# Four of every eight output-projection heads as split fp32r products, and the router's second choice moved into the score loop

## The chip, the cores and the metric

One core of a Trainium2 chip runs the whole program. The metric is the device time of one execution in microseconds (us); the profile is one more execution, recorded by the hardware profiler. The engines are TensorE (PE; its weight loads are listed apart as PEld), VectorE (DVE), ScalarE (ACT), GpSimd (POOL) and SyncE (SP, which here only issues DMAs).

## The reference, cut to what matters

The input `x` holds 128 sequences of 64 tokens of width 128. A transformer block (self-attention, cross-attention to a context of 64 tokens, a gated MLP; each behind a layer norm that a condition modulates) is added to `x`, and then a mixture of eight experts of which each token uses two:

```python
def mha(xq, ctx, wq, wk, wv, wo, bo):            # 16 heads of 64
    q, k, v = xq @ wq, ctx @ wk, ctx @ wv
    attn = softmax(einsum("bhqd,bhkd->bhqk", q, k) / sqrt(64))
    return concat_heads(einsum("bhqk,bhkd->bhqd", attn, v)) @ wo + bo
...
q, k, v = split(hidden @ wqkv.T, 3)              # the router
attn = softmax(q[..., :, None] * k[..., None, :])
logits = einsum("bsej,bsj->bse", attn, v)
top_logits, idx = top_k(logits, 2)
```

All inputs, weights and results are float32.

## The kernel before, in words

**Folding.** In the setup the kernel multiplies the weights of a head together once: `M` = wq·wk (used to make the "keys" of a head from the normed input) and `V` = wv·wo, a 128x128 matrix for each head. So a head's attention output is `V` applied to the attention-weighted input, and the eight heads of a group add up in one PSUM bank, `psO`.

**Two ways to multiply in float32.** An fp32 matmul is used as it is (L761, two records for each instruction in the trace). Or an operand is split into a rounded part of type fp32r (hi) and the rest (lo), and `mm3` (L269 to L273) adds three fp32r products, lo·hi, hi·lo and hi·hi. The keys, the gated MLP and the router use `mm3`, the projection with `V` uses plain fp32.

**Tiling.** The 8192 tokens are cut into 16 chunks of 512 tokens (`NC`), each of four tiles of 128. A round `i` has four slots `u`: attention 1 heads 0 to 7 and 8 to 15 (u = 0, 1) for chunk i, attention 2 likewise (u = 2, 3) for chunk i-1. The other stages of a chunk lie in later slots of the same loop: layer norms, MLP (up-projections in u = 2 and u = 3), router. Each engine has its own function `slot(i, u)`, and the order of its instructions there is written out by hand; a `wait_ge` on a semaphore holds the engine's whole queue. An engine's stages that belong to other chunks hang in a tuple `hooks`, as (place h, lag, function): they come at place h of the slot's second loop, for chunk i-lag.

**A slot** has two loops. In the score loop (p = 0 to 3, the tiles) PE transposes the probabilities of the slot before (`turn`), multiplies them with the input (`weigh`), and makes this slot's scores (`scores`); ACT copies the weighted input of the slot before from PSUM to `tt` (`weigh_hi`, two copies for each tile) after it has taken the exponentials of the tile before (`exp`); DVE takes maxima and subtracts them (`peak`, L1331 and L1334) and, from p = 2, adds up the exponentials (`total`, L1339 and L1341); POOL multiplies by the reciprocal sums (`prob`, L1781). In the key loop (h = 0 to 8) PE makes the keys of head h for the next slot (`next_key`, L272 through `mm3`), places stages of other chunks, and applies `V` to head h-2 of the slot before (`project`, L761); heads 6 and 7 come after the loop. ACT copies the keys from PSUM (`keys_hi`).

**What a bank waits for.** The first key of u = 3 goes to a PSUM bank that the weighted input of tile 2 used, so PE waits there until ACT has copied both halves of tile 2 to `tt` (`t_free`, in `next_key`). On ACT these copies stand behind the exponentials of tile 2, and these behind DVE's second `peak` instruction of tile 2.

**The router** of chunk i-3: `router_qk`, `router_sub`, `router_mul` and `router_out` on POOL (u = 1 and u = 2), sums and the dot product on DVE (`router_sum`, `router_dot` in u = 2). The first choice, `top_first` (L1478 to L1482), ends DVE's slot u = 2. The second choice, `top_second` (L1489, then L1478 to L1482), and `counts` (L1493, L1494, three times L1501) stand at h = 0 and h = 1 of the key loop of u = 3. Each of these is a chain of small instructions, every one of which waits for the one before (`rstep`). PE's `place` in u = 3 needs the counts.

**The next chunk's layer norm**, `ln1` on DVE in u = 2 (four times L1365, four times L1382, L1385), is transposed by PE at h = 6 of that slot (`ln_turn`).

Of the kernel before, what the change touches and what calls it, by code (L numbers as in the profile page):

```python
# [13 lines left out]
P = 128  # L14
# [3 lines left out]
def pixart_block_moe(nc, t_in, out):  # L18
# [25 lines left out]
    SCALE = float(DH) ** -0.5  # L44
    UNITS = 2 * H // HG
# [29 lines left out]
    with ctx:  # L75
# [45 lines left out]
        tb1 = sb("tb1", [1, E, CT * (GROUPS[0][1] - GROUPS[0][0]) // P])  # L121
        tb2 = sb("tb2", [1, 2, TMX, E])
        tb3 = sb("tb3", [1, 4, TMX])

        with ExitStack() as phase_a:
# [3 lines left out]
            M0, V0 = sa("M0", [P, 2, H, D], F32R), sa("V0", [P, H, D])  # L129
# [4 lines left out]
            M1, V1 = sa("M1", [P, 2, H, D], F32R), sa("V1", [P, H, D])  # L134
            Mw, Vw = [M0, M1], [V0, V1]
# [6 lines left out]
            with ExitStack() as working:  # L142
# [22 lines left out]
                sm = sw("sm", [P, NT, HG])  # L165
            with ExitStack() as staging:
# [16 lines left out]
        with ExitStack() as phase_b:  # L183
# [3 lines left out]
            skip = sbb("skip", [P, 4096 + 2048 + 2048 + 1024 + 64 + 32])  # L187
# [37 lines left out]
        t_done, tt_done = sem("t_done"), sem("tt_done")  # L225
        k_done, kp_done = sem("k_done"), sem("kp_done")
# [18 lines left out]
        rt_tot, rt_mul, rt_dotted, rt_rec, rt_done = sem("rt_tot"), sem("rt_mul"), sem("rt_dotted"), sem("rt_rec"), sem("rt_done")  # L245
# [6 lines left out]
        st_rows, st_pad, st_dm = sem("st_rows"), sem("st_pad"), sem("st_dm")  # L252
# [9 lines left out]
        cb_sum, cb_done = sem("cb_sum"), sem("cb_done")  # L262
# [164 lines left out]
        def _(sp):  # L427
# [195 lines left out]
            sp.wait_ge(st_rows, 16 * 2 * NT * NC)  # L623
# [25 lines left out]
        def _(pe):  # L649
# [100 lines left out]
            def project(i, u, h):  # L750
# [4 lines left out]
                if h == 0 and g == 0:  # L755
# [278 lines left out]
        def _(act):  # L1034
# [8 lines left out]
            def setup_copy(n, tile):  # L1043
# [934 lines left out]
```

## Time and profile before

| what | us |
|---|---|
| median of 3 runs | 2206.98 |
| lowest and highest of them | 2206.38, 2214.72 |
| the profiled execution: its time | 2212.4 |
| the profiled execution: its span, first to last instruction | 2209.6 |

The span has 16 rounds that overlap at their ends, a setup of some 50 us ahead of them, and a stage of expert tiles behind. The times of rows in a timeline are microseconds from the span's start. A row of a timeline gives its start, how long it took, engine, line, operation, output and inputs, shapes, how many instructions it merges, and in brackets how long the engine had been idle and what ended that. The records of matmuls overlap (their ends are modelled), so a matmul's cost is read from start to start.

### The profile page before, as it was taken

The page shows a single profiled execution, that of the slowest core. Times are in us where ns is not written, and L with a number is a line of the kernel's source. Part 1 is how long each engine was busy: PE and PEld are TensorE (multiplying, and loading weights), DVE is VectorE, ACT ScalarE, POOL GpSimd, SP SyncE. Part 2 cuts the span into 40 slices and gives each one's busy share as a digit, 9 for nine tenths or more (in the row PEclk, how much of TensorE's full clock was granted, in tenths as well). Part 3 has the DMA queues.
Part 4 walks back from the last instruction along what each step waited for, and adds up shares of the span by engine and source line. Part 5 has one row for each costly group of instructions (what it writes and reads, how often), then busy time and mean ns, then how long its engine had stood idle before and what let it go on. Part 6 is the DMA issues. An engine that isn't in the chain of part 4 may idle for free. (4 is left out here: it accounts for less than half of the span.)

```text
span 2209.6 us, 37960 instructions
## 1 busy us (share of the span) xinstructions
PE 2089.6 (95%) x11004; PEld 1331.7 (60%) x11004; DVE 1282.8 (58%) x3373; ACT 1386.6 (63%) x2629; POOL 825.2 (37%) x1022
## 2 busy tenths in 40 slices
PE   6899999999999999999999999999999797898896
PEld 5455555555555555555555555555555466788896
DVE  4454656565656565666666565656654644455465
ACT  3566666676667576767675767666666556565564
POOL 1222323434343433342424333333323443556553
PEclk9999999999999999999999999999999799999998
DMA  4111111111111212112111111211114111112256
GB/s 128 44 34 33 48 34 49 48 49 44 48 43 50 57 37 57 43 49 53 38 53 43 49 50 45 57 44 48 39 34 122 44 47 44 53 51 62 58 180 204
DMA packets 134432, 127.73 MB, mean 58 GB/s; under 512 B 14649, under 2 KB 108377, under 8 KB 134298
## 3 DMA queue, kind: packets, MB, share of 16 engines
q1 hardware_dynamic: 125018, 108.03, 17.8%
q0 software_dynamic: 9280, 18.28, 2.5%
q8 instruction: 40, 0.66, 0.1%
q14 instruction: 94, 0.77, 0.1%
HBM read 86.63 MB, written 40.67 MB: 58 GB/s over the span
## 5 line engine op out<-in xcount | busy, mean ns | idle before, releaser
L1781 POOL TENSOR_TENSOR pr<-pr,sm 128x512 f32<-128x512 f32 x256 | 263.9, 1045 | 810.5 <-DVE sm L1341 810.5
L761 PE MATMUL ps<-tt,V 128*128 128x512 f32 x1024 | 503.1, 595 | 3.9 <-ACT tt L1036 3.9
L1036 ACT ACTIVATE kp<-ps 128x512 f32<-128x512 f32 x512 | 294.0, 599 | 199.9 <-PE ps L272 186.7
L1331 DVE TENSOR_REDUCE mx<-ps 128x8 f32<-128x512 f32 x256 | 176.8, 691 | 347.1 <-PE ps L718 347.1
L1036 ACT ACTIVATE tt<-ps 128x512 f32<-128x512 f32 x512 | 275.1, 590 | 43.0 <-PE ps L748 42.7
L718 PE MATMUL ps<-kp,hf 128*64 128x256 f32 x2048 | 279.2, 394 | 14.3 <-DVE pr L1334 11.2
L272 PE MATMUL ps<-cT,M 128*128 128x512 f32 x768 | 267.9, 472 | 0.0
L272 PE MATMUL ps<-hk,M 128*128 128x512 f32 x768 | 250.0, 449 | 1.9 <-DVE hk L1390 1.9
L718 PEld LDWEIGHTS ps<-kp,hf 128*64 128x64 f32 x2048 | 125.5, 137 | 205.5 <-DVE pr L1334 141.1
L1036 ACT ACTIVATE pt<-ps 128x512 f32<-128x512 f32 x256 | 153.4, 599 | 150.9 <-PE ps L730 146.2
L863 PE MATMUL ps<-xT,wt 128*128 128x128 f32 (+1 forms) x1728 | 225.5, 282 | 18.5 <-DVE ux L1596 7.7
L761 PEld LDWEIGHTS ps<-tt,V 128*128 128x128 f32 x1024 | 183.4, 190 | 94.8 <-issue 68.0
L863 PEld LDWEIGHTS ps<-xT,wt 128*128 128x128 f32 (+1 forms) x1728 | 206.8, 188 | 27.1 <-issue 20.9
L272 PEld LDWEIGHTS ps<-cT,M 128*128 128x128 f32 x768 | 142.9, 190 | 108.5 <-issue 66.3
L272 PEld LDWEIGHTS ps<-hk,M 128*128 128x128 f32 x768 | 142.7, 191 | 88.3 <-issue 50.8
L1064 ACT ACTIVATE pr<-pr 128x512 f32<-128x512 f32 x256 | 161.8, 632 | 52.6 <-DVE pr L1334 51.0
L1334 DVE TENSOR_TENSOR pr<-ps,mx 128x512 f32<-128x512 f32 x256 | 177.0, 691 | 8.7
L730 PEld LDWEIGHTS ps<-ident,pr 128*128 128x128 f32 x1024 | 113.7, 141 | 110.1 <-issue 79.9
L1596 DVE TENSOR_TENSOR ux<-ps,sl 128x384 f32<-128x384 f32 x144 | 80.0, 556 | 170.9 <-ACT sl L1198 133.6
L1339 DVE TENSOR_REDUCE sm<-pr 128x8 f32<-128x512 f32 x256 | 169.1, 661 | 1.0
L1887 POOL DMA_INDIRECT y_s<-yo,tg x144 | 146.2, 1015 | 61.8 <-POOL tg L1883 35.6
L730 PE MATMUL ps<-ident,pr 128*128 128x128 f32 x1024 | 164.1, 283 | 4.0 <-ACT kp L1036 2.0
(219 smaller groups left out, 3037.9 us busy)
## 6 DMA issues: line engine op xcount, KB each, us to landing
mod<-emb_s SPq DMA_DIRECT2D x96, 256.0 KB, 4.4
xr<-rows_s SPq DMA_DIRECT2D x144, 66.0 KB
cb<-y_s SPq DMA_DIRECT2D x32, 256.0 KB
x_in<-in_x_dram SPq DMA_DIRECT2D x16, 256.0 KB, 4.4
xn_s<-x_in SPq DMA_DIRECT2D x16, 256.0 KB, 2.0
res<-xn_s SPq DMA_DIRECT2D x16, 256.0 KB, 2.8
c_in<-in_ctx_dram SPq DMA_DIRECT2D x16, 256.0 KB, 4.8
y_s<-res SPq DMA_DIRECT2D x16, 256.0 KB, 2.1
```

Source lines behind the costliest of these rows:

```text
L272: mm = nc.tensor.matmul(ps, w(i), m(j), start=(first and n == 0), stop=(last and n == 2))
L718: mm = nc.tensor.matmul(psS[p % 2][64 * j:64 * j + 64, :].rearrange("p (h s k) -> p h s k", h=HH, s=2)[:, :, s, :], hf[u // 2][:, cols], k ...
L730: mm = nc.tensor.transpose(psT[:, k * P:(k + 1) * P], pr[:, p, k * P:(k + 1) * P], ident[:])
L761: mm = nc.tensor.matmul(psO[:], Vw[a][:, g * HG + head_at(h), :], tt[:, h, :], start=(g == 0 and h == 0), stop=(g == 1 and h == HG - 1))
L863: mm = nc.tensor.matmul(bank[0:w, k * P:(k + 1) * P], wt[:, r % 2, at + k * P:at + k * P + w], xT[:, r % 2, :], start=True, stop=True)
L1036: return nc.scalar.activation(o, i, ACT.Copy)
L1064: nc.scalar.activation(pr[:, p, :], pr[:, p, :], ACT.Exp, scale=SCALE).then_inc(exp_done, 1)
L1331: nc.vector.tensor_reduce(mx[:, p % 2, :], heads(psS[p % 2][:]), AX_X, ALU.max).then_inc(max_done, 1)
L1334: tensor(heads(pr[:, p, :]), heads(psS[p % 2][:]), mx[:, p % 2, :].unsqueeze(2).broadcast_to([P, HG, 64]), ALU.subtract).then_inc(sub_done, 1)
L1339: nc.vector.tensor_reduce(sm[:, p, :], heads(pr[:, p, :]), AX_X, ALU.add).then_inc(sum_done, 1)
L1781: tensor(v, v, sm[:, p, :].unsqueeze(2).broadcast_to([P, HG, 64]), ALU.mult).then_inc(prob_done, 1)
L1887: nc.gpsimd.indirect_dma_start(y2_s, bass.IndirectOffsetOnAxis(ap=tg[:, r:r + 1], axis=0), yo[:, r, :], None, bounds_check=bound, oob_is_e ...
```

## The change

Each projection of eight heads is cut in two. Heads 0 to 3 stay plain fp32. Heads 4 to 7 become three fp32r products: their `V` is split in the setup (`V0r`, `V1r`), and their rows of `tt` are split in each slot. Tiles 0 to 2 are split on POOL in the score loop (`split`: a product with ones that rounds to fp32r, and a subtraction for the rest), tile 3 on ACT (`last_split`, at h = 1) and DVE (`last_rest`, at h = 2 in u = 0 and 1, at h = 3 in u = 2 and 3). PE's `project` of head 4 waits for both.

POOL's `prob` moves by one place: tile 0 in the score loop at p = 3, ahead of the last `split`, the others at h = 0 to 2. `top_second` and `counts` move into DVE's score loop of u = 3, behind the `peak` of tile 0 and of tile 1. `router_dot` goes from h = 4 to h = 5 of u = 2, behind `ln1`; `router_mul` from h = 2 to h = 1. Some semaphores are merged (`st_dm`, `rt_dotted`, `cb_sum`) and the table `tb1` shares space with `tb2`.

```diff
@@ sizes
+    HF = HG // 2
+    HR = HG - HF
@@ tiles of phase A
-            M0, V0 = sa("M0", [P, 2, H, D], F32R), sa("V0", [P, H, D])
+            M0, V0 = sa("M0", [P, 2, H, D], F32R), sa("V0", [P, 2, HF, D])
+            V0r = sa("V0r", [P, 2, 2, HR, D], F32R)
...
+                tt_h, tt_l = (sw(f"tt_{k}", [P, HR, CT], F32R) for k in "hl")
@@ PE, project
-                mm = nc.tensor.matmul(psO[:], Vw[a][:, g * HG + head_at(h), :], tt[:, h, :],
-                                      start=(g == 0 and h == 0), stop=(g == 1 and h == HG - 1))
+                if h < HF:
+                    nc.tensor.matmul(psO[:], Vw[a][:, g, h, :], tt[:, h, :], start=(g == 0 and h == 0), stop=False)
+                    return
+                if h == HF:
+                    pe.wait_ge(tr_lo, 3 * seq(i, u) + 3)
+                    pe.wait_ge(last_lo, seq(i, u) + 1)
+                halves = tt_h[:, h - HF, :], tt_l[:, h - HF, :]
+                mm = mm3(psO[:], lambda k: Vr[a][:, k, g, h - HF, :], lambda k: halves[k], first=False, last=(g == 1 and h == HG - 1))
@@ ACT, setup copy of a V tile
-                    op = copy(Vw[a][:, 8 * (g // 2) + g % 2:8 * (g // 2) + 4:2, :], ps[:, 0:2 * P].rearrange("p (a b) -> p a b", a=2))
+                    at, src = 2 * (g % 2), ps[:].rearrange("p (a two b) -> p a two b", a=2, two=2)
+                    copy(Vw[a][:, g // 2, at:at + 2, :], src[:, :, 0, :])
+                    op = copy(Vr[a][:, 0, g // 2, at:at + 2, :], src[:, :, 1, :])
@@ ACT, slot
+            def last_split(i, u):
+                act.wait_ge(tt_done, t_count(i, u, 3))
+                copy(tt_h[:, :, 3 * P:], tt[:, HF:HG, 3 * P:]).then_inc(last_hi, 1)
...
                     if h < HG and then:
                         keys_hi(*after(i, u), h)
+                    if h == 1 and last:
+                        last_split(li, lu)
@@ DVE, setup rest of a V tile
-                    op = nc.vector.tensor_copy(Vw[a][:, 8 * (g // 2) + 4 + g % 2:8 * (g // 2) + 8:2, :], ps[:, 2 * P:].rearrange("p (a b) -> p a b", a=2))
+                    at, src = 2 * (g % 2), ps[:].rearrange("p (a two b) -> p a two b", a=2, two=2)
+                    hi, lo = (Vr[a][:, k, g // 2, at:at + 2, :] for k in range(2))
+                    op = tensor(lo, src[:, :, 1, :], f32(hi), ALU.subtract)
@@ DVE, slot
+            def last_rest(i, u):
+                dve.wait_ge(last_hi, seq(i, u) + 1)
+                tensor(tt_l[:, :, 3 * P:], tt[:, HF:HG, 3 * P:], f32(tt_h[:, :, 3 * P:]), ALU.subtract).then_inc(last_lo, 1)
...
                     if u == 1 and p == 0 and ok(i - 3):
                         norm4(i - 3)
+                    if u == 3 and p == 0 and ok(i - 3):
+                        top_second(i - 3)
+                    if u == 3 and p == 1 and ok(i - 3):
+                        counts(i - 3)
...
-                         2: ((2, 3, router_sum), (4, 3, router_dot), (3, 2, lambda c: ln_lo(c, 2)), (4, -1, ln1), (6, 2, lambda c: glu_mul(c, 0)), (7, 2, lambda c: glu_split_lo(c, 0)), (8, -1, lambda c: ln_lo(c, 0)), (8, 3, top_first)),
-                         3: ((0, 3, top_second), (1, 3, counts), (3, 0, after_attn1), (4, 0, stats2), (place_bank(i - 3)[2], 3, place_out), (6, 3, gates), (7, 0, norm2))}[u]
+                         2: ((2, 3, router_sum), (3, 2, lambda c: ln_lo(c, 2)), (4, -1, ln1), (5, 3, router_dot), (6, 2, lambda c: glu_mul(c, 0)), (7, 2, lambda c: glu_split_lo(c, 0)), (8, -1, lambda c: ln_lo(c, 0)), (8, 3, top_first)),
+                         3: ((3, 0, after_attn1), (4, 0, stats2), (place_bank(i - 3)[2], 3, place_out), (6, 3, gates), (7, 0, norm2))}[u]
...
+                    if h == (2, 2, 3, 3)[u] and last:
+                        last_rest(li, lu)
@@ POOL, slot
+            def split(i, u, p):
+                n = 3 * seq(i, u) + p
+                cols = slice(p * P, (p + 1) * P)
+                pool.wait_ge(tt_done, t_count(i, u, p))
+                tensor(tt_h[:, :, cols], tt[:, HF:HG, cols], allone[:].unsqueeze(1).broadcast_to([P, HR, P]), ALU.mult).then_inc(tr_hi, 1)
+                pool.wait_ge(tr_hi, n + 1)
+                tensor(tt_l[:, :, cols], tt[:, HF:HG, cols], f32(tt_h[:, :, cols]), ALU.subtract).then_inc(tr_lo, 1)
...
                 for p in range(NT):
                     if u == 2 and p == 1 and ok(i - 3):
                         router_sub(i - 3)
+                    if p == 3 and here:
+                        prob(i, u, 0)
+                    if p >= 1 and last:
+                        split(li, lu, p - 1)
...
-                         2: ((2, 3, router_mul), (4, 3, router_out)),
+                         2: ((1, 3, router_mul), (4, 3, router_out)),
...
-                    if h < NT and here:
-                        prob(i, u, h)
+                    if h + 1 < NT and here:
+                        prob(i, u, h + 1)
```

## Rows read from the trace of the kernel before

**Rows 1.** The page: busy time of each engine, share, instructions.

```profile
PE 2089.6 (95%) x11004; PEld 1331.7 (60%) x11004; DVE 1282.8 (58%) x3373; ACT 1386.6 (63%) x2629; POOL 825.2 (37%) x1022
```

**Rows 2.** Windows: the four slots of one round, 1008.95 to 1115.47, summed.

```profile
sum 106.52, PE 106.42 PEld 61.03 DVE 67.01 ACT 71.30 POOL 38.89; mean PE 26.61 PEld 15.26 DVE 16.75 ACT 17.82 POOL 9.72
```

**Rows 3.** Timeline of PE in the key loop of that round's u = 3.

```profile
1019.53 1.66 PE L272 MATMUL ps<-hk,M 128*128 128x512 f32 x6
1021.03 1.55 PE L272 MATMUL ps<-h,W 128*128 128x512 f32 x6
1022.42 0.86 PE L272 MATMUL ps<-hk,M 128*128 128x512 f32 x3
...
1025.80 1.02 PE L761 MATMUL ps<-tt,V 128*128 128x512 f32 x2
...
1028.42 0.85 PE L272 MATMUL ps<-hk,M 128*128 128x512 f32 x3
...
1036.99 2.74 PE L761 MATMUL ps<-tt,V 128*128 128x512 f32 x6
1039.57 0.60 PE L730 MATMUL ps<-ident,pr 128*128 128x128 f32 x4
```

**Rows 4.** Groups by line on POOL: busy us, mean ns, idle before.

```profile
L1781 POOL TENSOR_TENSOR pr<-pr,sm 128x512 f32<-128x512 f32 x256 | 263.9, 1045 | 810.5 <-DVE sm L1341 810.5
```

**Rows 5.** Timeline of POOL, end of u = 1: products of two full streams.

```profile
1084.29 1.28 POOL L1806 TENSOR_TENSOR htm<-htm,mod 128x512 f32<-128x512 f32 x1 [2.15 <-DVE htm L1365]
1085.65 1.28 POOL L1808 TENSOR_TENSOR htm<-htm,mod 128x512 f32<-128x512 f32 x1
1086.88 1.27 POOL L1814 TENSOR_TENSOR tmp<-tmp,res 128x512 f32<-128x512 f32 x1
```

**Rows 6.** Timeline of DVE beside them.

```profile
1085.78 1.17 DVE L1354 TENSOR_SCALAR lv<-lv 128x4 f32<-128x4 f32 x1
```

**Rows 7.** Timeline of DVE in the key loop of u = 3: sums, second choice, counts.

```profile
1020.66 0.20 DVE L1341 RECIPROCAL sm<-sm 128x8 f32<-128x8 f32 x1
1020.78 0.14 DVE L1489 SCALAR_TENSOR_TENSOR rl<-mk,rt_o 128x32 f32<-128x32 f32 x1
...
1021.17 0.86 DVE L1479 TENSOR_TENSOR req<-rl,rtop 128x32 f32<-128x32 f32 x1
...
1022.74 0.69 DVE L1339 TENSOR_REDUCE sm<-pr 128x8 f32<-128x512 f32 x1
...
1023.73 0.19 DVE L1494 TENSOR_TENSOR ms<-mk 128x32 f32<-128x32 f32 x1
1023.95 1.30 DVE L1501 TENSOR_TENSOR mc<-mc,ms 128x8 f32<-128x8 f32 x3
```

**Rows 8.** Timeline of DVE in the score loop of the same u = 3.

```profile
1014.02 0.69 DVE L1334 TENSOR_TENSOR pr<-ps,mx 128x512 f32<-128x512 f32 x1
1015.96 0.69 DVE L1331 TENSOR_REDUCE mx<-ps 128x8 f32<-128x512 f32 x1 [1.24 <-PE ps L718]
```

**Rows 9.** Timeline of ACT there: copies to `tt` of tile 0 and tile 2.

```profile
1013.71 1.07 ACT L1036 ACTIVATE tt<-ps 128x512 f32<-128x512 f32 x2
...
1017.94 1.07 ACT L1036 ACTIVATE tt<-ps 128x512 f32<-128x512 f32 x2
```

**Rows 10.** Timeline of DVE in u = 2: rest of the MLP's input, end of `ln1`.

```profile
1104.67 0.69 DVE L1390 TENSOR_TENSOR h<-ps,h 128x512 fp32r<-128x512 f32 x1 [0.80 <-ACT h L1036]
...
1108.30 0.69 DVE L1385 TENSOR_TENSOR h<-h,mod 128x512 f32<-128x512 f32 x1
```

**Rows 11.** Timeline of PE in u = 2: projection ahead of the MLP, turn of `ln1`.

```profile
1104.87 1.02 PE L761 MATMUL ps<-tt,V 128*128 128x512 f32 x2
...
1110.91 0.60 PE L768 MATMUL ps<-ident,h 128*128 128x128 f32 x4
```

**Rows 12.** Timeline of POOL in u = 2: `router_sub`.

```profile
1096.27 0.63 POOL L1826 TENSOR_TENSOR oT<-oT 128x256 f32<-128x256 f32 x1 [4.21 <-DVE oT L1454]
```

**Rows 13.** Timeline of DVE in an early round: `ln1` beside POOL's products.

```profile
157.46 2.22 DVE L1365 TENSOR_SCALAR x_in<-x_in,lv 128x128 f32<-128x128 f32 x4
```

More of the change, by code:

```diff
@@ L120, in pixart_block_moe @@
         TMX = TB * BODIES[0]
-        tb1 = sb("tb1", [1, E, CT * (GROUPS[0][1] - GROUPS[0][0]) // P])
         tb2 = sb("tb2", [1, 2, TMX, E])
         tb3 = sb("tb3", [1, 4, TMX])
+        n1 = CT * (GROUPS[0][1] - GROUPS[0][0]) // P
+        tb1 = tb2[0:1, 0].rearrange("p a e -> p (a e)")[:, 0:E * n1].rearrange("p (e n) -> p e n", e=E)
         with ExitStack() as phase_a:
@@ L133, in pixart_block_moe @@
             h1 = sa("h1", [P, NT, D])
-            M1, V1 = sa("M1", [P, 2, H, D], F32R), sa("V1", [P, H, D])
-            Mw, Vw = [M0, M1], [V0, V1]
+            M1, V1 = sa("M1", [P, 2, H, D], F32R), sa("V1", [P, 2, HF, D])
+            V1r = sa("V1r", [P, 2, 2, HR, D], F32R)
+            Mw, Vw, Vr = [M0, M1], [V0, V1], [V0r, V1r]
             W1 = sa("W1", [P, 2, 2 * DFF], F32R)
@@ L186, in pixart_block_moe @@
             WE = sbb("WE", [P, E, WS])
-            skip = sbb("skip", [P, 4096 + 2048 + 2048 + 1024 + 64 + 32])
+            skip = sbb("skip", [P, 4096 + 2048 + 2048 + 1024 + 64 + 32 + 4 * HR * D])
             xr = sbb("xr", [P, TB, RW])
@@ L225, in pixart_block_moe @@
         t_done, tt_done = sem("t_done"), sem("tt_done")
+        tr_hi, tr_lo, last_hi, last_lo = sem("tr_hi"), sem("tr_lo"), sem("last_hi"), sem("last_lo")
         k_done, kp_done = sem("k_done"), sem("kp_done")
@@ L251, in pixart_block_moe @@
         rw_cp, pl_done, pl_out = sem("rw_cp"), sem("pl_done"), sem("pl_out")
-        st_rows, st_pad, st_dm = sem("st_rows"), sem("st_pad"), sem("st_dm")
+        st_rows, st_pad = sem("st_rows"), sem("st_pad")
+        DM = 16 * NG
         tb, tb_pad, tb_done = sem("tb"), sem("tb_pad"), sem("tb_done")
@@ L261, in pixart_block_moe @@
         ld_cb = [sem(f"ld_cb{q}") for q in range(4)]
-        cb_sum, cb_done = sem("cb_sum"), sem("cb_done")
+        cb_done = sem("cb_done")
         st_cb = [sem(f"st_cb{q}") for q in range(4)]
@@ L493, in first_tiles @@
                 sp.wait_ge(tb_done, 1)
-                sp.wait_ge(st_rows, 16 * 2 * NT * GROUPS[0][1])
+                sp.wait_ge(st_rows, DM + 16 * 2 * NT * GROUPS[0][1])
                 sp.wait_ge(st_pad, 16 * E)
-                sp.wait_ge(st_dm, 16 * NG)
                 sp.wait_ge(s_done, 32 * NC)
@@ L611, in store_cb @@
             def store_cb(c, q):
-                sp.wait_ge(cb_done, c + 1)
+                sp.wait_ge(cb_done, 2 * c + 2)
                 sp.dma_start(out_v[c], cb[q][0][:].rearrange("p (t d) -> p t d", t=NT)).then_inc(st_cb[q], 16)
@@ L622, in _ @@
             sp.wait_ge(tb_done, 2)
-            sp.wait_ge(st_rows, 16 * 2 * NT * NC)
+            sp.wait_ge(st_rows, DM + 16 * 2 * NT * NC)
             sp.wait_ge(st_pad, 2 * 16 * E)
@@ L1435, in norm4 @@
                 if not first(c):
-                    dve.wait_ge(st_rows, 16 * 2 * NT * c)
+                    dve.wait_ge(st_rows, DM + 16 * 2 * NT * c)
                     dve.wait_ge(hx[3], c)
@@ L1461, in router_dot @@
                 dve.wait_ge(rt_mul, c + 1)
-                nc.vector.tensor_reduce(rt_dot, qk4, AX_X, ALU.add).then_inc(rt_dotted, 1)
+                nc.vector.tensor_reduce(rt_dot, qk4, AX_X, ALU.add).then_inc(rt_rec, 1)
                 dve.wait_ge(rt_tot, c + 1)
@@ L1515, in place_out @@
                 if not first(c):
-                    dve.wait_ge(st_rows, 16 * 2 * NT * c)
+                    dve.wait_ge(st_rows, DM + 16 * 2 * NT * c)
                 nc.vector.tensor_copy(ridx[:], ridf[:]).then_inc(rt_idx, 1)
@@ L1699, in combine @@
                 dve.wait_ge(ld_cb[q], 48 * nth)
-                tensor(cb[q][0][:], cb[q][0][:], cb[q][1][:], ALU.add).then_inc(cb_sum, 1)
-                dve.wait_ge(cb_sum, done)
+                tensor(cb[q][0][:], cb[q][0][:], cb[q][1][:], ALU.add).then_inc(cb_done, 1)
+                dve.wait_ge(cb_done, 2 * done - 1)
                 tensor(cb[q][0][:], cb[q][0][:], cb[q][2][:], ALU.add).then_inc(cb_done, 1)
@@ L1772, in _ @@
             for g in range(NG):
-                nc.gpsimd.dma_start(rows_s[OFF[g] + E * REG[g]:OFF[g] + E * REG[g] + P, :], zrow[:]).then_inc(st_dm, 16)
+                nc.gpsimd.dma_start(rows_s[OFF[g] + E * REG[g]:OFF[g] + E * REG[g] + P, :], zrow[:]).then_inc(st_rows, 16)
             pool.wait_ge(consts, 3)
@@ L1832, in router_out @@
             def router_out(c):
-                pool.wait_ge(rt_dotted, c + 1)
-                pool.wait_ge(rt_rec, c + 1)
+                pool.wait_ge(rt_rec, 2 * c + 2)
                 if not first(c):
@@ L1845, in row_ids @@
                     pool.wait_ge(rt_id, 2 * c)
-                    pool.wait_ge(st_rows, 16 * 2 * NT * c)
+                    pool.wait_ge(st_rows, DM + 16 * 2 * NT * c)
                 tensor(rows_u[:, :, :, D + 1], idf[:], rows_u[:, :, :, D + 2], ALU.add).then_inc(rt_id, 1)
```

2 lines of the change are left out of this document (1 added, 1 removed).

## The prediction

> **What bounds the kernel now.** I read the page first, then the busy times of one round's four slots, then each engine's timeline in that round. The reader sees on the page that PE is busy 95% of the span and no other engine above 63% [rows 1]. Over the four slots of a steady round PE is busy 106.42 of 106.52 us [rows 2]. So a microsecond taken from PE in the rounds is a microsecond of the total, and a wait of any length put before PE costs its full length. What must be found is what the new work makes PE wait for. The sum is made against the profiled execution, 2212.4 us, that is its span of 2209.6 and 2.8 around it; it is 5.4 above the median of 2206.98, and I move the result by that at the end. A measurement of this kernel tells about 0.5% (11 us) from no change.
>
> **What is saved.** Three plain fp32 heads run from 1036.99 to 1039.57, so a head is 0.86 us. Six fp32r products of the same size run from 1021.03 to 1022.42, so one is 0.232 and a head of three is 0.695 [rows 3]. A head saves 0.165, the four heads of a slot 0.66, and the 64 slots with a projection 42.2 us. The Trainium skill, page "TensorE: Matmul & The Clock Gate", section "Back-to-back issue gap", gives N/2.4 + 2.5 ns, 216 ns at 512 columns, where the row has 232. By it the head would be 0.65, the saving about 12 us larger, and the sum about 2180; the row decides.
>
> **A hidden wait that goes.** In u = 3 the second MLP up-projection follows the projection at 1025.80, and the keys after it start at 1028.42: 2.62 us for work of 0.86 + 6 x 0.232 = 2.25 [rows 3]. The 0.37 is a wait for DVE's gating product, which stands behind the second choice, two sums and the counts in DVE's queue (1020.78 to 1025.25 at least [rows 7]). With both moved away it is ready in time: 0.37 x 13 rounds (i = 3 to 15) = 4.8 us back.
>
> **POOL's new work.** A pair of split products reads two full streams of 512 elements. Such products take 1.28, and a dependent one starts 0.08 after the one before [rows 5]; the product that reads one column for 64 elements takes 1.045 [rows 4]. I take 1.28, since both operands of either split are full streams; 1.045 is the other bound. A slot gains 3 pairs of some 2.7 us, 8 us in all. POOL sat idle 810.5 us ahead of its 256 probabilities, 12.7 in each slot [rows 4], and the probabilities are wanted only in the next slot. So in u = 0 and u = 1 I cost POOL's new work at nothing: the idle time covers it, and without that cover it would add up to 8 us to a slot.
>
> **How POOL and DVE meet.** A small DVE instruction with two inputs in SBUF, 0.19 us alone as `ms` shows, took 0.86 beside a product on POOL; three `mc`, of 8 elements each, took 1.30 together [rows 7]. At the end of u = 1 a DVE step began 0.13 behind POOL's second product and ended 0.02 behind that product's end, 1.17 us later [rows 5, 6]. So such a step stands still until the product is over. A dependent DVE step follows its forerunner by 0.03 (`ms` to `mc` [rows 7]), POOL's dependent product by 0.08, but a product that depends on nothing starts even before the last one ends (1086.88 against 1086.93 [rows 5]). Of a chain of DVE steps, then, one is held by each product, and one more slips through where POOL's product waits for a semaphore.
>
> **u = 3, score loop.** The second choice needs 1.96 us less the 0.67 of its held step, 1.3 [rows 7]; DVE's idle time ahead of the maximum of tile 2 is 1.24 [rows 8], its timeline has the same ahead of tile 1, and an instruction that waits for nothing starts 0.08 before the last one's end (1020.78 against 1020.86 [rows 7]). It fits while POOL is idle, which it is until tile 0 is in `tt`. That is at 1014.78 [rows 9], so POOL's first split product starts at about 1014.87. The counts start at about 1014.63 (1014.02 + 0.69 - 0.08 [rows 8]). `rdf` and `ms` get through; the first `mc` is held by the hi product to 1016.2; the second slips into the gap; the third is held by the lo product to 1017.7. Without POOL they would end at 1015.6, inside the idle time ahead of tile 2. So the maximum of tile 2 starts at 1017.7 and not at 1015.96: 1.75 late. Queued behind it are the subtraction, ACT's exponentials and the copies of tile 2, which ended at 1019.01 [rows 9] and now end at 1020.77; the first key of the next slot, at 1019.53 [rows 3], needs them. Its slack is 0.4 after 0.1 for the semaphore, so PE stands 1.3. Of this kind there are 13 rounds with keys behind (i = 3 to 15): 16.9 us. Its bounds are nothing and 3.8 (rival A).
>
> **u = 2, key loop.** `last_split` takes ACT 0.5 (half of the pairs of 1.07 [rows 9]) ahead of the copy of the MLP's input. Its rest on DVE, 1104.67 to 1105.36 [rows 10], ends at 1105.88. PE's array is free for it at 1104.87 + 0.86 = 1105.73 [rows 11], and 0.1 for the semaphore makes the start 1105.98: PE stands 0.25, and I take 0.32 with the first product's start-up. Times 14 rounds (i = 2 to 15): 4.5 us.
>
> Then `ln1`. It ended at 1108.30 + 0.69 = 1108.99 [rows 10], and PE turns it at 1110.91 [rows 11]: 1.9 to spare, 2.2 with the 0.3. POOL's first split of this slot stands behind `router_sub`, which ends at 1096.90 [rows 12]; six split products and one probability later, at about 1105.7, it begins three more probabilities and `router_mul`, without a gap. Ahead of or in `ln1` DVE now has: 0.5 from the late input, 0.69 of `last_rest`, less some 0.6 of `router_dot` (a reduction and a reciprocal), which now stands behind; and `last_rest` and the first three norm steps each wait for the rest of a product, some 0.6, 2.35 together. An early round shows the pattern: four norm steps took 2.22 beside POOL's probabilities [rows 13], about twice what the same four take undisturbed in the steady round. So `ln1` ends at 1111.95, with 0.1 to PE at 1112.05, where PE would turn it at 1111.2: 0.8 of standing, in the 12 rounds i = 3 to 14: 9.6 us. Bounds: nothing, with split products of 1.045, and 2.0, if the fourth norm step and the last addition are held too. A gain is excluded, as PE found no wait here.
>
> **Edits with one answer.** PE's new wait ahead of head 4 stands at h = 6, by the reckoning above 5 us or more behind the last split: nothing. `last_split` and `last_rest` in u = 0, 1 and 3 lie in ACT's and DVE's idle time of the key loop; what is behind them, keys copies and the next stage, has a microsecond or more. POOL's scatters in u = 0 go out later by what of the 8 us its idle time ahead of the first probability does not take; `norm4` in u = 1 overwrites their rows, and would be late next. SP issues nothing new. The setup has one more ACT copy of half size for eight V tiles: 1 us, between nothing and 3.
>
> **Sum.** -42.2 - 4.8 + 16.9 + 4.5 + 9.6 + 1 = -15.0. From 2212.4 that is 2197.4, and from the median 2192.
>
> **Rivals.**
> A, slower: the counts lose every race in u = 3. Then `ms` and the three `mc` each wait out one of POOL's four products in a row, and the counts end at about 1020.2, 4.2 late; PE stands 3.8 in 13 rounds, 49.4 where I have 16.9. The total is 2224. It decides from 2.9 late on, where the sum is zero. For it: a step 0.13 behind POOL lost [rows 5, 6], `ms` starts only 0.1 ahead of POOL, and the two later products need no semaphore of their own chain. Against: 0.03 against 0.08 in the gap between hi and lo. The Trainium skill, page "SBUF — State Buffer", section "Who interferes with whom", says that whichever of the two issues first holds the shared port pair for the whole instruction; by that rule the order of issue alone decides between A and my forecast.
> B, much faster: neither wait reaches PE, because the steps slip between products or the products are shorter. Then -42.2 - 4.8 + 4.5 + 1 = -41.5, 2165. For it: these are instructions of 4 to 32 elements, and the slack is 0.4 and 2.2. Against: rows 6, 7 and 13.
> C, between: three of the four steps are held, 2.9 late, PE stands 2.5: sum zero, 2207.
> D: a head of three products costs no less than 0.86, through its three weight loads or its place behind fp32 matmuls; only the new waits are left, 2234. Against: keys in the same loop run at 0.232 a product.
>
> **How the numbers follow.** Forecast 0.40, A 0.18, B 0.22, C 0.17, D 0.03. The forecast alone spans 2182 to 2207 by the bounds of its two waits, and beyond -0.5% (2196) lies 0.28 of its 0.40. Faster by over 0.5%: 0.28 + 0.22 = 0.50. Within 0.5%: 0.12 + 0.17 = 0.29. Slower: 0.21. The range 2165 to 2222 leaves out D, the far half of A and the near edge of B, some 0.2.
>
> **What would show it.** Right: the projection's second half at L272-like spacing, 0.66 less from head 4 to the next slot; DVE's `mc` in u = 3 between 1014 and 1018 of the round with two of about a microsecond; the maximum of tile 2 some 1.7 late; PE's first key of u = 3 waiting for `tt`; the turn of `ln1` waiting for DVE. Wrong: these waits absent (B), the counts running into the second split (A, C), or PE waiting somewhere that I cost at nothing, ahead of head 4 or of a turn of probabilities.

## The result, and the profile after

The changed kernel took 2227.88 us, median of 10 runs (2225.66 to 2234.14), beside 2205.73 for the kernel before (10 runs): a ratio of 1.0101, 95% interval 1.0085 to 1.0116. It is 22 us slower where 14 us less was forecast. The profiled execution of after took 2226.16 us, with a span of 2224.4. On the page its busy times, which answer to [rows 1], read:

```profile
PE 2061.1 (93%) x11260; PEld 1383.8 (62%) x11260; DVE 1402.9 (63%) x3437; ACT 1418.5 (64%) x2701; POOL 1326.8 (60%) x1406
```

PE is busy 28.5 us less, and yet the span is 14.8 longer: PE waits 43 us more. POOL has gained 500 us. The windows of four slots of after (u = 3, 0, 1, then the u = 2 just ahead of them; columns: length, busy us of PE, PEld, DVE, ACT, POOL, granted clock, DMA share, GB/s) answer to [rows 2]:

```profile
1022.40:1056.03 33.63, 31.23 (x144) 20.18 (x143) 24.32 (x65) 23.31 (x37) 16.74 (x17) 0.95 0.11 30
1056.03:1080.53 24.50, 24.50 (x124) 14.83 (x123) 12.85 (x31) 16.67 (x30) 19.01 (x18) 1.00 0.26 68
1080.53:1105.22 24.69, 24.69 (x129) 15.23 (x128) 19.68 (x51) 15.59 (x29) 17.65 (x15) 1.00 0.06 21
996.22:1022.40 26.18, 25.19 (x124) 14.85 (x122) 18.11 (x35) 17.71 (x32) 16.80 (x19) 1.00 0.25 69
sum 109.00, PE 105.61 PEld 65.08 DVE 74.95 ACT 73.29 POOL 70.20; mean PE 26.40 PEld 16.27 DVE 18.74 ACT 18.32 POOL 17.55
```

The reader is to see three things. In u = 0 and u = 1 PE is busy all the time, so these two slots show the saving alone. In u = 2 and u = 3 PE stands 1.0 and 2.4 us. And u = 3 has a mean granted clock of 0.95, the only slot below 1.00. The slot lengths, from the first turn of probabilities of a slot to that of the next, in both traces:

| slot | before | after | change | forecast |
|---|---|---|---|---|
| u = 0 | 25.17 | 24.50 | -0.67 | -0.66 |
| u = 1 | 25.36 | 24.69 | -0.67 | -0.66 |
| u = 2 | 25.38 | 26.18 | +0.80 | +0.46 (-0.66 + 0.32 + 0.8) |
| u = 3 | 30.62 | 33.63 | +3.01 | +0.27 (-0.66 - 0.37 + 1.3) |

Added up over the 63 slot lengths, u = 0 gives -7.0, u = 1 -9.9, u = 2 +8.7, u = 3 +33.2, the setup +1.3 and the last three slots -4.3: +21.9. The spans of the two traces differ by 14.8 only, as the stage behind the slots is 7.1 shorter in the trace of after; this stage is between 1.1 and 14.4 shorter than in the trace of before in all the kernels below, so I read nothing from it, and that 21.9 lies near the 22.2 between the medians is partly luck. Of the slots, u = 3 is what has to be explained. PE's timeline of after there, which answers to [rows 3]:

```profile
1035.46 2.15 PE L280 MATMUL ps<-hk,M 128*128 128x512 f32 x6 [2.40 <-ACT tt L1049]
1037.40 2.66 PE L280 MATMUL ps<-h,W 128*128 128x512 f32 x6
```

The first key waits 2.40 us for the copies to `tt`; the forecast had this wait at 1.3, its rival C at 2.5. Then six products of the MLP's up-projection take 2.66 where they took 1.55 before [rows 3]. The windows of after over the standing and over the products behind it show why:

```profile
1033.10:1035.40 2.30, 0.00 (x0) 0.00 (x0) 2.23 (x5) 1.60 (x4) 1.16 (x2) 1.00 0.00 0
1036.60:1039.90 3.30, 3.30 (x9) 2.62 (x8) 1.66 (x5) 3.02 (x5) 3.22 (x4) 0.51 0.00 0
```

The granted clock is 0.51, the lower of the two levels (1.2 GHz): PE, which had done nothing from 1033.06 to 1035.46, works at half speed from about 1036.4 for 3.4 us. A product starts every 0.427 us instead of 0.232, so eight of them lose 8 x 0.195 = 1.56. What delayed `tt`, in the timelines of DVE, POOL and ACT of after, which answer to [rows 7 to 9]:

```profile
1026.85 0.69 DVE L1355 TENSOR_REDUCE mx<-ps 128x8 f32<-128x512 f32 x1
1027.58 0.69 DVE L1358 TENSOR_TENSOR pr<-ps,mx 128x512 f32<-128x512 f32 x1
1028.18 0.15 DVE L1522 TENSOR_TENSOR rdf<-rtop 128x4 f32<-128x4 f32 x1
1028.37 1.26 DVE L1523 TENSOR_TENSOR ms<-mk 128x32 f32<-128x32 f32 x1
1029.66 2.56 DVE L1530 TENSOR_TENSOR mc<-mc,ms 128x8 f32<-128x8 f32 x3
1032.35 0.69 DVE L1355 TENSOR_REDUCE mx<-ps 128x8 f32<-128x512 f32 x1
...
1028.30 1.28 POOL L1823 TENSOR_TENSOR tt_h<-tt,allone 128x512 fp32r<-128x512 f32 x1 [8.89 <-ACT tt L1049]
1029.66 1.30 POOL L1825 TENSOR_TENSOR tt_l<-tt,tt_h 128x512 fp32r<-128x512 f32 x1
1030.93 1.26 POOL L1823 TENSOR_TENSOR tt_h<-tt,allone 128x512 fp32r<-128x512 f32 x1
...
1034.34 2.04 ACT L1049 ACTIVATE tt<-ps 128x512 f32<-128x512 f32 x4
```

`ms` starts 0.07 behind POOL's hi product and ends 0.05 behind its end. Of the three `mc` the first slips into the gap, and the second and third are held by the next two products, 2.56 in all. In each of the 12 steady rounds three steps are held; in two of them the first is `rdf` instead of `ms`. The maximum of tile 2 starts 4.77 behind the subtraction of tile 1 (1027.58), where it was 1.94 [rows 8]: 2.8 late. The copies of tile 2, the first two of ACT's four, end at about 1035.4, when the first key starts.

Why `ms` came too late shows in the maximum of tile 1, at 1026.85 above, 4.45 behind the slot's start. In the kernel before it is 4.34 behind (the slot starts at 1008.95):

```profile
1013.29 0.69 DVE L1331 TENSOR_REDUCE mx<-ps 128x8 f32<-128x512 f32 x1 [1.24 <-PE ps L718]
```

The second choice ahead of it takes 1.3 where 1.24 were idle, and delays it by 0.1. So the counts begin 5.78 behind the slot's start and not 5.68, while POOL's first product starts at 5.90, where the prediction had it within 0.02.

In u = 2, DVE, POOL and PE of after, which answer to [rows 10, 11], and last PE of the kernel before:

```profile
1011.92 1.43 DVE L1370 TENSOR_TENSOR tt_l<-tt,tt_h 128x512 fp32r<-128x512 f32 x1
1013.27 3.01 DVE L1394 TENSOR_SCALAR x_in<-x_in,lv 128x128 f32<-128x128 f32 x4
...
1017.69 0.69 DVE L1414 TENSOR_TENSOR h<-h,mod 128x512 f32<-128x512 f32 x1
...
1011.75 2.49 POOL L1816 TENSOR_TENSOR pr<-pr,sm 128x512 f32<-128x512 f32 x2
...
1012.11 1.63 PE L280 MATMUL ps<-h,W 128*128 128x512 f32 x6
...
1018.44 0.66 PE L781 MATMUL ps<-ident,h 128*128 128x128 f32 x4 [0.90 <-DVE h L1414]
...
1107.12 0.86 PE L272 MATMUL ps<-cT,M 128*128 128x512 f32 x3
...
1109.82 1.25 PE L272 MATMUL ps<-cT,M 128*128 128x512 f32 x3
```

`last_rest` takes 1.43 instead of 0.69 and the four norm steps 3.01 instead of 1.02 (from 1105.87 on before), both beside POOL's products; experiments 5 and 9 test what holds them. `ln1` ends at 1018.38 and the turn waits for it. From the projection's start at 1011.00 to the keys behind the up-projection it is 2.57 instead of 2.25 (1104.87 to 1107.12), the 0.32 of the forecast. From the keys at 1016.27 to the turn it is 2.17 instead of 1.09 (1109.82 to 1110.91), 1.1 where 0.8 was forecast.

### The profile page after: what moved, and what is told of

Read it like the earlier page. It is cut to its first block and busy times, and to the rows that moved or that the text cites. A ratio compares the mean times of both kernels' runs of the same rounds, so it can differ in the third digit from the quotient of the medians.

```text
span 2224.4 us, 39345 instructions
## 1 busy us (share of the span) xinstructions
PE 2061.1 (93%) x11260; PEld 1383.8 (62%) x11260; DVE 1402.9 (63%) x3437; ACT 1418.5 (64%) x2701; POOL 1326.8 (60%) x1406
## 5 line engine op out<-in xcount | busy, mean ns | idle before, releaser
L1823 POOL TENSOR_TENSOR tt_h<-tt,allone 128x512 fp32r<-128x512 f32 x192 | 246.8, 1286 | 290.2 <-ACT tt L1049 289.2
L1049 ACT ACTIVATE kp<-ps 128x512 f32<-128x512 f32 x512 | 300.5, 600 | 179.9 <-PE ps L280 176.6
L1816 POOL TENSOR_TENSOR pr<-pr,sm 128x512 f32<-128x512 f32 x256 | 283.0, 1123 | 69.5 <-DVE sm L1365 69.5
L280 PE MATMUL ps<-hk,M 128*128 128x512 f32 x768 | 252.3, 453 | 29.4 <-ACT tt L1049 27.5
L769 PE MATMUL ps<-tt,V 128*128 128x512 f32 x512 | 260.7, 594 | 3.5 <-ACT tt L1049 3.5
L280 PE MATMUL ps<-cT,M 128*128 128x512 f32 x768 | 255.4, 455 | 0.0
L1825 POOL TENSOR_TENSOR tt_l<-tt,tt_h 128x512 fp32r<-128x512 f32 x192 | 245.3, 1278 | 15.1
L280 PEld LDWEIGHTS ps<-hk,M 128*128 128x128 f32 x768 | 147.3, 197 | 112.5 <-issue 43.8
```

The costliest lines, as they stand in the source:

```text
L280: mm = nc.tensor.matmul(ps, w(i), m(j), start=(first and n == 0), stop=(last and n == 2))
L769: nc.tensor.matmul(psO[:], Vw[a][:, g, h, :], tt[:, h, :], start=(g == 0 and h == 0), stop=False)
L1049: return nc.scalar.activation(o, i, ACT.Copy)
L1816: tensor(v, v, sm[:, p, :].unsqueeze(2).broadcast_to([P, HG, 64]), ALU.mult).then_inc(prob_done, 1)
L1823: tensor(tt_h[:, :, cols], tt[:, HF:HG, cols], allone[:].unsqueeze(1).broadcast_to([P, HR, P]), ALU.mult).then_inc(tr_hi, 1)
L1825: tensor(tt_l[:, :, cols], tt[:, HF:HG, cols], f32(tt_h[:, :, cols]), ALU.subtract).then_inc(tr_lo, 1)
```

## The experiments

One theory and two rivals stood at the start. The theory: PE's standing in u = 3 comes from the counts meeting POOL's split products, and the standing in turn brings the half clock. The rivals: the moved choice itself is too long for the score loop; or the half clock comes from the new fp32r work (more load on PE) and not from the standing. All kernels, with the one before timed beside them on the same chip:

| kernel | us | ratio to before, 95% |
|---|---|---|
| choice back in the key loop | 2214.11 | 1.0030 to 1.0076 |
| choice moved alone, no split | 2189.25 | 0.9920 to 0.9957 |
| splits late in u = 3 | 2183.90 | 0.9900 to 0.9933 |
| useless products in the standing | 2210.15 | 1.0019 to 1.0048 |
| u = 2 alone mended | 2200.45 | 0.9971 to 0.9996 |
| three moves | 2170.34 | 0.9834 to 0.9873 |
| splits late, PE stands 1.2 | 2189.47 | 0.9916 to 0.9958 |
| splits late, PE stands 2.5 | 2224.24 | 1.0073 to 1.0116 |
| POOL clear of both chains | 2151.76 | 0.9736 to 0.9763 |

**1. The choice back in the key loop, splits kept.**

```diff
-                    if u == 3 and p == 0 and ok(i - 3):
-                        top_second(i - 3)
-                    if u == 3 and p == 1 and ok(i - 3):
-                        counts(i - 3)
-                         3: ((3, 0, after_attn1), ...
+                         3: ((0, 3, top_second), (1, 3, counts), (3, 0, after_attn1), ...
```

> The changed kernel with the second choice and the counts put back to h = 0 and h = 1 of the key loop of u = 3; the split products stay. Theory (the counts are held by POOL's split products, PE stands 2.5 us for tile 2 and then runs 3.4 us at the lower clock): the standing ahead of the first key of u = 3 is gone, the granted clock stays at 1.00 there, but choice and counts are now held in the key loop by split and probability products, so the gating product comes later and PE stands some 1.5 us ahead of the second up-projection. u = 3 takes about 31.4 us (33.6 in the changed kernel, 30.6 before), total 2205 +- 8. Rival (the split itself makes PE late in u = 3, wherever the counts stand): u = 3 stays at 33.6, total 2228.

Measured 2214.11, ratio 1.0053: by the two ratios 11 us faster than after, but 9 above the middle of the forecast and outside its 8. The rival that the fp32r heads alone cost 20 us falls. The place of the choice matters, but the key loop is no free place either. There the steps meet the third split pair and the probabilities. DVE's and PE's timelines of this kernel:

```profile
1135.22 1.34 DVE L1509 TENSOR_TENSOR req<-req,pri 128x32 f32<-128x32 f32 x1
1136.59 0.19 DVE L1510 TENSOR_REDUCE rfe<-req 128x4 f32<-128x32 f32 x1
...
1034.32 1.67 PE L280 MATMUL ps<-h,W 128*128 128x512 f32 x6 [1.10 <-DVE tmp L1471]
...
1141.76 2.08 PE L280 MATMUL ps<-h,W 128*128 128x512 f32 x6 [1.88 <-DVE tmp L1471]
```

The hidden wait of 0.37 ahead of the second up-projection has grown to between 0.93 and 2.26 from round to round. Behind 1.10 the clock stays at 1.00 (u = 3 takes 31.07), behind 1.88 it falls (33.64).

**2. The choice moved alone, in the kernel before.** The edit is the opposite one: the four lines in, the two hooks out, nothing of the split.

> The kernel before with one part of the change alone: second choice and counts in the score loop of u = 3, no split. Theory: POOL is idle there, the chain fits the idle time of DVE, no step is held; the wait of 0.37 us ahead of the second up-projection goes. u = 3 about 30.25 us, total some 5 us less than before, 2201. Rival (the place itself is wrong, the chain delays the maxima whatever POOL does): u = 3 over 32 us, total over 2220.

Measured 2189.25, ratio 0.9938: 13.6 us faster where 5 were foreseen. The choice fits into the score loop, so this rival falls. DVE and, in the last u = 3, PE of this kernel:

```profile
1119.00 0.57 DVE L1501 TENSOR_TENSOR mc<-mc,ms 128x8 f32<-128x8 f32 x3
...
1658.92 1.44 PE L272 MATMUL ps<-h,W 128*128 128x512 f32 x5
```

Three `mc` take 0.57 beside an idle POOL, where they took 1.30 [rows 7] and 2.56. Each steady u = 3 is 30.26, 0.36 shorter than before: the forecast's 0.37, in 12 rounds 4.3. Of the other 9 us the last u = 3 gives 4.1. The two slots behind it are 1.2 and 6.2 shorter, but they are about as much shorter in kernels whose last u = 3 gained nothing (1.4 and 6.2 in the kernel of experiment 7), so that this part is not shown to be the choice's. In the last u = 3 no keys lie ahead of the up-projection to cover the choice. In the kernel before, PE's row there and the windows over the standing and behind it:

```profile
1665.93 2.06 PE L272 MATMUL ps<-h,W 128*128 128x512 f32 x6 [2.61 <-DVE tmp L1442]
...
1663.40:1665.90 2.50, 0.00 (x0) 0.00 (x0) 2.26 (x9) 0.64 (x2) 0.70 (x2) 1.00 0.00 0
1667.20:1670.20 3.00, 3.00 (x6) 1.68 (x6) 1.92 (x14) 1.97 (x2) 0.98 (x1) 0.50 0.86 236
```

A standing of 2.61 with products at half clock behind it: both prices that u = 3 of after pays stood in the trace of before, in a slot that I had not read. That kernel has no fp32r heads, which speaks against the second rival already.

**3. The splits of u = 3 behind POOL's first probability.** The counts then meet an idle POOL; no work is added or left out.

```diff
                     if p == 3 and here:
                         prob(i, u, 0)
-                    if p >= 1 and last:
-                        split(li, lu, p - 1)
+                    for q in ((0, 1, 2) if p == 3 else ()) if u == 3 and here else (p - 1,):
+                        if p >= 1 and last:
+                            split(li, lu, q)
```

> The changed kernel with one order changed on POOL: in u = 3 the three splits come behind the probability of tile 0, which waits for a sum of DVE that stands behind the counts; so the counts meet an idle POOL. Theory: mc takes 0.17 us each, the first key comes at its old place in the slot (10.6 us behind its start), the clock stays at 1.00, u = 3 is 30.62 - 0.66 - 0.37 = 29.6 us; u = 2 stays at 26.2; total 2205.7 - 42.2 - 4.8 + 1.45 x 13 = 2178. Rival (the split itself): the splits are as many, u = 3 stays over 32, total over 2215.

Measured 2183.90, ratio 0.9916: by the ratios 41 us faster than after, through the order of POOL's queue alone, and 6 above the forecast. DVE and POOL of this kernel:

```profile
1008.66 0.19 DVE L1523 TENSOR_TENSOR ms<-mk 128x32 f32<-128x32 f32 x1
1008.89 0.57 DVE L1530 TENSOR_TENSOR mc<-mc,ms 128x8 f32<-128x8 f32 x3
...
1013.03 1.28 POOL L1823 TENSOR_TENSOR tt_h<-tt,allone 128x512 fp32r<-128x512 f32 x1
```

The counts take what they take alone. A u = 3 is 30.0 to 30.7, with the clock at 1.00. It is not the 29.6 that the saving allows, as the later split products now hold the gating product in the key loop (1.5 instead of 0.69).

**4. Useless products in the standing.** Three plain fp32 products into the projection's bank, which the next projection clears, ahead of the first key of u = 3 in after; PE has more to do, and everything else is as in after.

```diff
                 if last:
                     weigh(li, lu, 3)
+                if u == 3 and here and last and then and ok(i - 3):
+                    pe.wait_ge(o_out[0], i + 1 if ok(i) else NC)
+                    for _ in range(3):
+                        nc.tensor.matmul(psO[:], ident[:], hf[1][:], start=True, stop=True)
```

> The changed kernel with three useless fp32 products of 512 columns (2.6 us of PE) put into PE's wait ahead of the first key of u = 3, into a bank that is cleared afterwards. Theory, its second part (after the wait PE runs at 1.2 GHz for 3.4 us and loses some 1.6 us): the clock stays at 1.00 in u = 3, the slot falls from 33.6 to about 32.1, total 2228 - 18 = 2210, though PE does more. If the lost time is only the wait itself, the total stays at 2228 or rises by what the filling outlasts the wait.

Measured 2210.15, ratio 1.0033: by the ratios 15 us faster than after, with 2.6 us more of PE's work in each of 12 rounds. PE of this kernel:

```profile
1132.74 2.84 PE L955 MATMUL ps<-hf,ident 128*128 128x512 f32 x6
1135.38 1.66 PE L280 MATMUL ps<-hk,M 128*128 128x512 f32 x6
1136.87 1.56 PE L280 MATMUL ps<-h,W 128*128 128x512 f32 x6
```

The wait for `tt` is now covered, the products behind it run at full clock, and the steady u = 3 is 32.2, that is 30.62 - 0.66 - 0.37 + 2.64. The half clock is not brought by load: more work removes it.

**5. u = 2 alone mended**, in after: ACT's split of the last tile behind its copy of the MLP's input, DVE's remainder behind `ln1`.

```diff
-                    if h == 1 and last:
+                    if h == (1, 1, 3, 1)[u] and last:
                         last_split(li, lu)
...
-                    if h == (2, 2, 3, 3)[u] and last:
+                    if h == (2, 2, 4, 3)[u] and last:
                         last_rest(li, lu)
```

> The changed kernel with, in u = 2 alone, ACT's split of the last tile put behind its copy of the MLP's input (4th key instead of 2nd) and DVE's remainder put behind ln1. In the changed kernel u = 2 is 1.46 us longer than the saved 0.66 leaves it: 0.32 of PE standing ahead of the up-projection and about 1.1 ahead of the turn of ln1. Theory: both come from these two late steps, and u = 2 falls from 26.18 to about 24.72; 13 to 14 rounds give 18 to 20 us, so 2228 - 19 = 2209. Rival 1: ln1 is late because its norm steps are held by POOL's products whatever is ahead of them; then only the 0.32 goes, u = 2 is about 25.9 and the time 2223. Rival 2: PE now waits at head 4 for the remainder behind ln1, and nothing is gained.

Measured 2200.45, ratio 0.9984. A u = 2 is 25.24: 0.94 of the 1.46 came back, 12 us over the rounds, so the theory held for two thirds. The rest of the gain was not foreseen, and u = 3 has a part in it, some 5 us in the profiled execution, and one early slot of u = 0 another 2.5. In this kernel u = 3 is 33.8 in one round and 32.27 in the next, as the windows over the products behind the standing show, in two rounds that follow each other:

```profile
1023.30:1026.60 3.30, 3.30 (x15) 2.67 (x16) 2.67 (x7) 3.28 (x7) 3.22 (x4) 1.00 0.00 0
1130.90:1134.20 3.30, 3.30 (x9) 2.59 (x8) 1.75 (x6) 3.12 (x5) 3.22 (x4) 0.51 0.00 0
```

with PE's first keys ahead of them:

```profile
1023.21 1.66 PE L280 MATMUL ps<-hk,M 128*128 128x512 f32 x6 [2.60 <-ACT tt L1049]
...
1129.89 2.05 PE L280 MATMUL ps<-hk,M 128*128 128x512 f32 x6 [2.60 <-ACT tt L1049]
```

The same standing of 2.60 is followed by full clock once and by half clock the next time; from the second steady round on the two alternate.

**6. Three moves together**: experiment 3, experiment 5, and in u = 3 the remainder one key later (a 4 in the last place of the second line of the diff above).

> The changed kernel with three moves: POOL's three split pairs of u = 3 behind its first probability (as in the run with the late splits, 2184), in u = 2 the late places of the last tile's split and remainder (as in the run beside this one), and in u = 3 the remainder of the last tile one key later, behind the gating product. Theory: the gains add up, since they lie in different stages: 2184 - 19 from u = 2, and 0.5 to 0.8 us in 13 rounds of u = 3, where PE now stands ahead of the second up-projection, about 8: 2157. It would beat both kernels (2203 and 2228). Rival: the standing only moves to the next step that is held by a POOL product; 2178 or more.

Measured 2170.34, ratio 0.9853: faster than both kernels, but 13 us above the forecast. The windows of u = 2 and u = 3 of this kernel:

```profile
1076.84:1102.07 25.23, 25.19 (x124) 14.97 (x123) 17.78 (x33) 17.73 (x32) 16.35 (x19) 1.00 0.29 75
1102.07:1132.38 30.31, 29.84 (x145) 18.91 (x144) 23.05 (x65) 22.94 (x38) 16.66 (x16) 1.00 0.10 29
```

The move in u = 3 gained nothing: the gating product is held just as long without the remainder ahead of it, and PE stands 0.47 ahead of the second up-projection, where it was some 0.2 in most rounds of experiment 3.

**7 and 8. A standing made to measure.** In the kernel of experiment 3, where PE does not stand at this place, PE waits ahead of the first key of u = 3 for POOL's first hi product, or for its first lo product.

```diff
+                if u == 3 and here and last and then and ok(i - 3):
+                    pe.wait_ge(tr_hi, 3 * seq(li, lu) + 1)
```

> The kernel with the late splits (2184), where PE does not stand at the end of the scores of u = 3, plus a wait of PE ahead of the first key of u = 3 for the first hi product of POOL: a standing of some 1.1 us in 13 rounds, with no work added or moved. It prices a short standing by itself. Theory: it costs its own length and no more, less what the later wait at the second up-projection (0.5) gives back: 13 x 0.6 to 13 x 1.1, 2192 to 2198, with the granted clock at 1.00 behind it. Rival: every standing brings the stretch at half clock, 1.5 us each, 20 us more: 2212 or above.

> As the run beside this one, but PE waits for the first lo product of POOL: a standing of some 2.4 us in 13 rounds, as long as the one in the changed kernel, but brought about with the counts unheld. Theory: the half clock in u = 3 of the changed kernel comes from PE's standing and from nothing else in the change; it appears here too, and each round costs 2.4 + 1.5, less the 0.5 given back: 13 x 3.4 = 44, 2228. Rival: the clock falls for another reason (DVE's held steps, the fp32r heads, power); then only the standing counts, 13 x 1.9 to 2.4, 2209 to 2215.

Measured 2189.47 for hi (ratio 0.9937) and 2224.24 for lo (ratio 1.0094). The windows over the products behind the standing, of hi:

```profile
1019.60:1023.00 3.40, 3.40 (x15) 2.78 (x16) 1.52 (x5) 2.77 (x5) 3.32 (x3) 1.00 0.00 0
```

and of lo, with PE's first keys:

```profile
1036.20:1039.00 2.80, 2.80 (x7) 2.23 (x8) 0.10 (x1) 0.66 (x2) 2.72 (x3) 0.50 0.00 0
...
1036.00 2.90 PE L280 MATMUL ps<-hk,M 128*128 128x512 f32 x6 [2.53 <-POOL tt_l L1827]
```

By the ratios the short standing of 1.2 us cost 5 us in all, less than foreseen, with the clock at 1.00. The long one of 2.53 cost 39. In 11 of the 12 rounds a u = 3 takes 33.8 to 34.1 instead of some 30.3, of which the standing itself explains 2.5, and the clock falls; in the first of the 12, behind a standing of 2.42, it stays at 1.00 (32.1). In this kernel the counts are not held, the heads are the same as in the one beside it, and the half clock is there nevertheless. The standing alone can bring it.

**9. POOL kept clear of both of DVE's chains**: experiment 6, with POOL's first split pair of u = 3 waiting for the counts and ahead of the first probability, and the last three probabilities of u = 2 waiting for `ln1`.

```diff
+                    if u == 3 and p == 1 and ok(i - 3):
+                        pool.wait_ge(rk, RS * (i - 3) + 16)
...
-                    if h + 1 < NT and here:
+                    if u != 2 and h + 1 < NT and here:
                         prob(i, u, h + 1)
...
+                    if u == 2 and h == 1 and here:
+                        if ok(i + 1):
+                            pool.wait_ge(mods[0], 2 * i + 4)
+                        for q in range(1, NT):
+                            prob(i, u, q)
```

> The kernel with the three moves (2170), with POOL kept clear of DVE's two chains. In u = 3 its first split pair waits for the counts and then goes ahead of the first probability, so that its later products, the ones that hold the gating product of the first quarter (1.59 instead of 0.69), end 2.7 us earlier. In u = 2 its last three probabilities wait for ln1. Theory: what is left in u = 2 (25.24 where the saved 0.66 allows 24.72) and in u = 3 (30.32 where it allows 29.6) is DVE's steps held by POOL's products. u = 2 falls to about 24.75, u = 3 by 0.3 to 0.6; 13 rounds give 10 to 14, and the time is 2156 to 2160. Rival: the norm steps of ln1 are slow in this place for another reason; u = 2 stays at 25.2 and the time is above 2163.

Measured 2151.76, ratio 0.9749: 2.5% faster than before and by the ratios 78 us faster than after, a little below the forecast. The windows of one round's four slots, and DVE's norm steps of `ln1` in u = 2:

```profile
983.46:1013.06 29.60, 29.60 (x145) 18.99 (x143) 21.35 (x65) 22.86 (x37) 17.06 (x17) 1.00 0.05 16
1013.06:1037.57 24.51, 24.51 (x124) 14.84 (x123) 12.83 (x31) 16.67 (x30) 19.72 (x18) 1.00 0.25 70
1037.57:1062.26 24.69, 24.69 (x130) 15.22 (x128) 19.68 (x51) 15.60 (x29) 17.65 (x15) 1.00 0.06 21
1062.26:1087.01 24.75, 24.75 (x123) 15.01 (x122) 16.64 (x34) 17.92 (x32) 17.12 (x19) 1.00 0.33 86
sum 103.55, PE 103.55 PEld 64.05 DVE 70.50 ACT 73.05 POOL 71.54; mean PE 25.89 PEld 16.01 DVE 17.62 ACT 18.26 POOL 17.89
...
1077.44 1.71 DVE L1394 TENSOR_SCALAR x_in<-x_in,lv 128x128 f32<-128x128 f32 x4
```

PE is busy in all of the 103.55 us. Each slot is its length before less 0.63 to 0.67, and u = 3 less another 0.36. Nothing of the change's cost is left in these slots, with the same products on POOL as in after.

## Why the prediction was wrong

By its own steps:

- **What bounds the kernel** held: PE's waits cost their full length or more, and the slots in which PE did not wait (u = 0, u = 1) became shorter by the saving alone.
- **What is saved**, 0.66 a slot: 0.67 measured in u = 0 and u = 1. The rival that a head of three products saves nothing is refuted.
- **The hidden wait** ahead of the second up-projection: 0.37 forecast, 0.36 in experiment 2. The count was off by one: the last of the 13 rounds has no keys, so there are 12. The last u = 3 gave 4.1 us in experiment 2 that were not in the sum; in after it gave nothing, as the counts are held there too and PE stands 4.03.
- **u = 3, score loop, is the step that failed**, in two ways. First, "`rdf` and `ms` get through": POOL's hi product started at 1028.30 and `ms` at 1028.37, so `ms` lost by 0.07, three steps were held, and PE stood 2.40 instead of 1.3. The forecast's own numbers held the reason: it put a second choice of 1.3 into an idle time of 1.24 and called it a fit, and the 0.1 by which the maximum of tile 1 was late, in experiment 2 as in after, is all the lead that `ms` was to have. That `ms` would have got through without the 0.1 is argued and not tested. (The lo product was also reckoned 0.15 too late: 1014.87 + 1.28 + 0.08 + 1.28 is 1017.51.) This is the wait of case C (2.9 late, PE stands 2.5), which I had at 0.17. Over the 12 rounds, with 1.8 to 2.6 in each, it makes 27.5 where the sum had 16.9. Second, the sum priced a standing at its own length. In after 11 of the 12 were followed by 3.4 us at the lower clock level, some 1.6 each: about 18 us that no case had. Experiments 7 and 8 price this alone, 4 removes it with more work, and 3 removes the standing itself. So C, priced at 2207, came out at 2228.
- **u = 2** was right in its mechanism: 0.32 as forecast, and the lateness of `ln1` 1.1 for 0.8, within its bounds (nothing to 2.0). This is 5 of the 37 us between forecast and result; u = 3 is 32. Experiments 5 and 9 show both parts: the late places of the last tile's split and remainder bring back 0.94, keeping POOL's products away from `ln1` nearly all of the rest (25.24 to 24.75).
- **Edits at nothing** held in the steady slots. The setup took 1.3 for 1, and one early slot of u = 0 took 2.3 us longer than before, where 0.7 less was forecast; why stays open.
- **The order of issue** decided, as in rival A, but for three steps and not for all four: `rdf`, 0.12 ahead of the product, took 0.15, and `ms`, 0.07 behind it, 1.26. The Trainium skill, page "SBUF — State Buffer", section "Who interferes with whom", says that a DVE instruction contends with POOL's reads when both of its inputs come from SBUF, and that a reduction does not. The trace agrees: beside POOL's products `ms` took 1.26 and `req` 1.34, while the reduction `rfe` took 0.19 and the maximum, which reads PSUM, 0.69. The norm steps of `ln1`, with one tensor and a column of numbers as inputs, were held as well.

The Trainium skill, page "TensorE: Matmul & The Clock Gate", section "HAM oscillation — how this bites in real kernels", tells of a kernel in which a wait of some 3 to 5 us for a DMA in each tile sends the clock down in each tile, so that the price is paid every time. In after the trace agrees, behind shorter waits (0.51 behind one of 2.40, and so in 11 of 12 rounds); in experiment 5 it agrees in about every second round only.

What stays open: what decides, of standings of 1.8 to 2.6 us, which are followed by the lower level. In the steady rounds of after and of experiments 1, 5 and 8, 34 of 43 were. In experiment 5, with standings of 2.25 to 2.60, it was about every second one; in experiment 1 one of 1.88 and two of 1.99 were, a third of 1.99 and one of 2.17 were not. Those of 1.2 and less had none behind them in the steady rounds. That a long standing is needed here is shown by experiments 3, 4 and 7; that it is always enough is not so.

## What to carry to other kernels

Work given to an "idle" POOL must be laid against DVE's chains of small instructions with two SBUF inputs, and against norm steps: each product of POOL can hold one step of a chain for its whole length, so start the products when the chain is over, or make them wait for its last step (with that, and the last tile's split moved as in experiment 6, the same change went from 1.0% slower to 2.5% faster). Do not price a wait of PE at its own length alone: look in the trace of before for a standing of like length, and read the granted clock of the products behind it. Read the last slots too; what is covered in the steady rounds can be bare at the end.

## What the runs showed of the hardware that I had not expected

PE at 1.2 GHz in the middle of a stretch in which it is busy 93% of the time: behind most standings of 1.8 to 2.6 us the products start every 0.427 us instead of 0.232, for 3.4 us, and full clock comes back. More work in the place of the standing made the program 15 us faster. A DVE instruction of 8 to 32 elements a partition, 0.17 to 0.19 alone, takes up to 1.3 beside a POOL product of 512, and a difference of under 0.1 in start decides.
